# Routing of a mixture of experts: bf16 counts, digit lists, and sixteen experts in one stage

## The chip, the cores and the metric

One Trainium2 chip, one of its cores. The metric is device microseconds of the whole program, the median of several runs; lower is better. The program is a chain of fourteen transformer-like stages over 2048 tokens of width 128; the change touches one of them, the expert-choice layer, which runs twice.

## The reference, cut to what matters

The layer is `x = x + 0.5 * ffn(layernorm(x))`, applied to 2048 tokens, once before and once after an attention layer:

```python
logits = flat_x @ gate_w.T                      # 2048 x 16
scores = softmax(logits, -1).T                  # 16 x 2048
topk_weight, topk_idx = top_k(scores, 256)      # each expert takes its 256 best tokens
xg = flat_x[topk_idx]
g = einsum('ecd,eid->eci', xg, Wg); u = einsum('ecd,eid->eci', xg, Wu)
h = gelu(g) * u
eo = einsum('eci,edi->ecd', h, Wd) * topk_weight[..., None]
flat_out = zeros_like(flat_x).at[topk_idx.reshape(-1)].add(eo.reshape(-1, d))
```

So there are 16 experts with a hidden width of 512, each on 256 tokens. A token may be chosen by several experts, hence the scatter adds.

## The kernel before, in words

Five engines run the same list of stages and meet at a barrier after each one (`Kit.end`; the DVE, ACT, POOL, PE and SP queues all wait for SP). Within a stage they are ordered by semaphores written out by hand; `own.step` makes DVE wait for its own last instruction, `own.did` only counts it. The layer (`L0Ffn.run`) has four parts.

**RouteShared** (a loop over four groups of 512 tokens) computes norm, scores and the shared expert. The change leaves it alone. It keeps the scores in a tile of 128 partitions x 16 token tiles x 16 experts, and writes rows of 128 normalised values and 16 scores to HBM (`n_and_scores`).

**Choose** (line 1622) finds, for each expert, the 256th largest score, by 15 rounds of two bits. A round makes three candidates for each expert (line 1679), compares all scores with each of them into an f32 tile (1681, three instructions of 256 elements), adds up over the 16 token tiles on DVE (1684, 768 elements to 48), adds up over partitions by one f32 matmul with ones (1661), compares the totals with 256 (1687) and takes each candidate that is reached with a predicated copy (1690, three of them). Then two prefix sums over tokens (1648, 1653, bf16 matmuls) turn the mask into a place in the list, 0 to 255, or over 4096 where a token is not chosen.

**Lists** (line 1716) is a loop of two iterations with a barrier after each; one iteration serves eight experts. For each expert, 16 instructions on DVE (1738) compare the places with the numbers 0 to 255, and 32 matmuls with two columns (1754) multiply that by the token numbers. Lines 1743 to 1745 join the halves into the index.

**Experts** (line 1760) is also a loop of two iterations of eight experts, each with a barrier and, on POOL, a drain and `dma_reset` (1807). In an iteration DVE copies the indices (1875), POOL issues all 16 gathers (1791, two per expert, 128 rows of 576 bytes each) and after them the scatters with addition (1801, two per expert). The two scatters of an expert are issued when its output is ready (`expert_out`, made on DVE at 1880) and when all earlier scatters have landed (`added`). SP loads the weights of an expert (1782, 768 KB) into one of two buffers, for expert j once expert j-2 is done. PE turns the rows (1818), multiplies up (1830, 1831) and down (1840) in units of 128 hidden columns, four per expert, with one unit of lead; ACT does the GELU (1871), DVE the product (1893). All these matmuls are f32.

Ahead of the Experts of the second call, SP issues the load of a page of 3.2 MB of weights for the next layer (`to_l1`, line 3180).

Of the kernel before, what the change touches and what calls it, by code (L numbers as in the profile page):

```python
# [1621 lines left out]
class Choose:  # L1622
# [5 lines left out]
    def __init__(self, kit, keep_scores, keep_place):  # L1628
        self.k, self.sc4, self.place = kit, keep_scores, keep_place
        mem = Arena(kit)  # L1630
        self.sc = keep_scores.rearrange("p g t e -> p (g t) e")
        self.low = mem(NE)
        self.cand, self.hit, self.bits = [mem(3, NE) for _ in range(3)]
        self.ge = mem(3, NT, NE)
        self.cnt = mem(3, NE)
# [33 lines left out]
    def vector(self, dve):  # L1669
# [3 lines left out]
        own.did(nc.vector.memset(self.low, 0.0))  # L1673
        low, cand, hit, bits = [v.bitcast(I32) for v in (self.low, self.cand, self.hit, self.bits)]
        for j in range(3):
            own.step(nc.vector.memset(bits[:, j], (j + 1) << (2 * self.ROUNDS - 2)))
        turned = self.ge.rearrange("p j t e -> p j e t")
        for r in range(self.ROUNDS):
            own.step(nc.vector.tensor_tensor(cand, bits, low.unsqueeze(1).to_broadcast([P, 3, NE]), ALU.bitwise_or))
# [11 lines left out]
        own.step(nc.vector.tensor_tensor(self.gt, self.sc, self.low.unsqueeze(1).to_broadcast([P, NT, NE]), ALU.is_gt))  # L1691
        nc.vector.tensor_reduce(self.cnt[:, 0], self.gt.rearrange("p t e -> p e t"), AX.X, ALU.add)\
            .then_inc(k.sem("counted"), 1)
        nc.vector.tensor_tensor(self.flag, self.sc, self.low.unsqueeze(1).to_broadcast([P, NT, NE]), ALU.is_equal)\
# [21 lines left out]
class Lists:  # L1716


    def __init__(self, kit, place, index):
        self.k, self.place, self.index = kit, place, index  # L1720
        mem = Arena(kit)
        self.at = mem(BATCH, NT)
        self.sel = [mem(NT * CAP // 2).bitcast(BF16).rearrange("p (t c) -> p t c", t=NT) for _ in range(2)]
        self.iota = mem(CAP // 2).bitcast(BF16)
        self.tok = mem(NT).bitcast(BF16).rearrange("p (t c) -> p t c", c=2)
        self.num = mem(BATCH * 2)
        self.half = mem(BATCH * 2)

    def vector(self, dve, i):
        k, nc, own = self.k, self.k.nc, self.k.own["dve"]  # L1730
        own.did(nc.vector.tensor_copy(self.iota, k.w("iota256")))
        own.did(nc.vector.tensor_copy(self.tok, k.w("token_parts").rearrange("p (t c) -> p t c", c=2)))
        own.step(nc.vector.tensor_copy(self.at, self.place[:, bass.ds(i * BATCH, BATCH), :]))
        for j in range(BATCH):
            if j >= 2:
                dve.wait_ge(k.sem("listed"), j - 1)
            for t in range(NT):
                ins = nc.vector.tensor_scalar(self.sel[j % 2][:, t, :], self.iota, self.at[:, j, t:t + 1], None,  # L1738
                                              ALU.is_equal)
            ins.then_inc(k.sem("selected"), 1)  # L1740
        dve.wait_ge(k.sem("listed"), BATCH)
        v = k.bank[0][:, 0:BATCH * 4].rearrange("p (a c) -> p a c", c=2)
        own.step(nc.vector.tensor_copy(self.half, v[:, :, 1]))
        own.step(nc.vector.scalar_tensor_tensor(self.num, v[:, :, 0], float(P), self.half, ALU.mult, ALU.add))
        nc.vector.tensor_copy(self.index[:, bass.ds(i * 2 * BATCH, 2 * BATCH)], self.num)

    def tensor(self, pe, i):
        k, nc = self.k, self.k.nc
        for j in range(BATCH):
            pe.wait_ge(k.sem("selected"), j + 1)  # L1750
            for t in range(NT):
                for h in range(2):
                    c = (2 * j + h) * 2
                    ins = nc.tensor.matmul(k.bank[0][:, c:c + 2], self.sel[j % 2][:, t, h * P:(h + 1) * P],
                                           self.tok[:, t, :], start=(t == 0 and h == 0), stop=(t == NT - 1),
                                           skip_group_check=True)
            ins.then_inc(k.sem("listed"), 1)


class Experts:  # L1760


    def __init__(self, kit, index):
        self.k, self.index = kit, index
        mem = Arena(kit)
        self.idx = mem(2 * BATCH).bitcast(U32)
        self.rows = mem(BATCH, 2, NEXT)
        self.w = [mem(WE) for _ in range(2)]
        self.nT = [mem(CAP) for _ in range(2)]
        self.a = [mem(CAP) for _ in range(2)]  # L1770
        self.h = [mem(CAP) for _ in range(2)]
        self.score = mem(BATCH, 2)
        self.out = mem(BATCH, 2, D)

    UNITS = [(j, u) for j in range(BATCH) for u in range(4)]

    def sync(self, sp, i, weights):
        k = self.k
        for j in range(BATCH):
            if j >= 2:  # L1780
                sp.wait_ge(k.sem("down_done"), 4 * (j - 1))
            sp.dma_start(self.w[j % 2], weights[bass.ds(i * BATCH + j, 1)].rearrange("o p n -> p (o n)"))\
                .then_inc(k.sem(f"expert_w{j % 2}"), 16)

    def gpsimd(self, pool, i, n_ext, dst):
        k, nc = self.k, self.k.nc
        pool.wait_ge(k.sem("idx"), 1)
        for j in range(BATCH):
            for h in range(2):
                c = 2 * j + h  # L1790
                nc.gpsimd.indirect_dma_start(self.rows[:, j, h, :], None, n_ext,
                                             bass.IndirectOffsetOnAxis(ap=self.idx[:, c:c + 1], axis=0))\
                    .then_inc(k.sem(f"gathered{j}"), 16)
        n = 0
        for j in range(BATCH):
            pool.wait_ge(k.sem("expert_out"), j + 1)
            for h in range(2):
                c = 2 * j + h
                if h == 0 and n:
                    pool.wait_ge(k.sem("added"), 16 * n)  # L1800
                nc.gpsimd.indirect_dma_start(dst, bass.IndirectOffsetOnAxis(ap=self.idx[:, c:c + 1], axis=0),  # L1801
                                             self.out[:, j, h, :], None, compute_op=ALU.add)\
                    .then_inc(k.sem("added"), 16)
                n += 1
# [1397 lines left out]
```

## Time and profile before

| | |
|---|---|
| median of 3 runs | 4060.29 us (4054.2 to 4066.76) |
| the profiled execution | 4073.22 us, span 4071.4 us |
| PE, DVE, ACT, POOL busy | 72%, 47%, 29%, 12% of the span |
| Choose of the first call | 91 to 167 us from the start of the span |
| Lists of the first call | 167 to 224.65 us, in two iterations |
| Experts of the first call | 224.65 to 375.87 us, in two iterations |
| Choose, Lists, Experts of the second call | 784 to 1072 us |
| chain that ended last | PE 57%, DVE 21%, ACT 8%, DMA 5% |

PE is TensorE, DVE VectorE, ACT ScalarE, POOL GpSimd, SP SyncE; SPq is a queue entry such as a DMA issue. The chain that ended last follows back from the last instruction, at each step to what released it. The granted clock of TensorE is given as a share of full speed: 0.50 is 1.2 GHz, 1.00 is 2.4 GHz. All stages stand one behind the other at barriers, so a stage that gets shorter moves everything behind it.

### The profile page before, as it was taken

How to read it: one execution, taken by the hardware profiler on the slowest of the kernel's cores; microseconds unless marked ns; L12 is line 12 of the kernel's file. 1: busy time of each engine (PE TensorE's matmuls, PEld its weight loads, DVE VectorE, ACT ScalarE, POOL GpSimd, SP SyncE). 2: the span in 40 equal slices, each digit the busy share in tenths (PEclk: the TensorE clock that was granted, in tenths of full speed). 3: DMA queues.
4: the chain of work that ended last, by engine and by line, in shares of the span. 5: the costliest groups of instructions: out<-in, count | busy, mean ns of one | idle time of the engine just before them, and what ended most of it. 6: DMA issues, size and time to landing. Idle time of an engine off the chain costs nothing.

```text
span 4071.4 us, 55034 instructions
## 1 busy us (share of the span) xinstructions
PE 2918.7 (72%) x21448; PEld 2000.1 (49%) x21504; DVE 1896.3 (47%) x5237; ACT 1186.2 (29%) x2070; POOL 480.4 (12%) x484
## 2 busy tenths in 40 slices
PE   4254676526759877686887868868787796887768
PEld 3144454325525655463464545525564562565545
DVE  3833554582374434426553352475425427442442
ACT  2012454201243122423322333242132434322242
POOL 0043211005230100001210000031000003010000
PEclk8577888757879689888886988978698897977988
DMA  3032000105201000010100000101000010100001
GB/s 117 16 95 73 11 5 10 38 0 149 56 0 42 2 1 1 1 38 1 42 2 0 1 1 1 38 0 43 1 1 1 1 38 1 42 2 1 1 1 38
DMA packets 48601, 92.65 MB, mean 23 GB/s; under 512 B 4160, under 2 KB 36928, under 8 KB 46272
## 3 DMA queue, kind: packets, MB, share of 16 engines
q1 hardware_dynamic: 37104, 80.54, 5.6%
q0 software_dynamic: 11264, 8.92, 1.5%
q8 instruction: 156, 2.56, 0.3%
q14 instruction: 77, 0.63, 0.1%
HBM read 78.70 MB, written 12.32 MB: 22 GB/s over the span
## 4 chain that ended last, share of the span: by engine, by line
PE 57%; DVE 21%; ACT 8%; DMA 5%; issue 4%; POOL 2%; SPq 1%; DVEq 1%; POOLq 1%; ACTq 0%; another core or an unknown queue 0%
PE bank L366 10%; PE bank L353 10%; PE bank L311 3%; DMA between<-x_out 3%; DVE arena L1738 2%; PE bank L355 2%; DVE arena L983 2%; DMA between<-arena 1%; PE bank L2063 1%; PE bank L1830 1%; ACT arena L1317 1%; PE bank L1831 1%; PE bank L1840 1%; DVE arena L1684 1%; PE bank L2793 1%
## 5 line engine op out<-in xcount | busy, mean ns | idle before, releaser
L366 PEld LDWEIGHTS bank<-weights_page,arena 128*128 128x128 f32 x3200 | 421.2, 193 | 202.5 <-issue 169.2
L366 PE MATMUL bank<-weights_page,arena 128*128 128x128 f32 x3200 | 427.6, 278 | 9.8 <-DVE arena L410 5.4
L353 PE MATMUL bank<-nT,weights_page 128*128 128x512 f32 x800 | 428.3, 620 | 0.0
L311 PE MATMUL bank<-ident_bf 128*128 128x256 bf16 x1440 | 247.3, 351 | 192.6 <-SPq L115 170.7
L302 POOL TENSOR_TENSOR arena<-arena,weights_sb 128x4 f32<-128x4 f32 x64 | 64.6, 1009 | 2411.6 <-DVE arena L288 1859.7
L532 DVE SCALAR_TENSOR_TENSOR x_res<-bank,arena,x_res 128x128 f32<-128x128 f32 x512 | 143.7, 343 | 349.5 <-PE bank L366 349.5
L311 PEld LDWEIGHTS bank<-ident_bf 128*128 128x128 bf16 x1440 | 175.9, 125 | 257.1 <-issue 203.7
L390 ACT ACTIVATE arena<-bank,weights_sb 128x512 f32<-128x512 f32 x288 | 197.7, 687 | 287.9 <-PE bank L353 287.2
L892 PE MATMUL bank<-arena,weights_sb 128*128 128x512 f32 x128 | 109.4, 950 | 135.8 <-DVE arena L993 135.8
L320 ACT COPY nT<-bank 128x512 f32<-128x512 f32 x60 | 35.1, 585 | 560.6 <-PE bank L314 560.6
L410 DVE SCALAR_TENSOR_TENSOR arena<-bank,weights_page,arena 128x512 f32<-128x512 f32 x128 | 96.1, 750 | 172.8 <-ACT arena L395 156.9
L395 ACT ACTIVATE arena<-bank,weights_page 128x512 f32<-128x512 f32 x128 | 87.8, 686 | 215.1 <-PE bank L355 215.1
L355 PE MATMUL bank<-nT,weights_page 128*128 128x512 f32 x288 | 148.3, 597 | 0.0
L353 PEld LDWEIGHTS bank<-nT,weights_page 128*128 128x128 f32 x800 | 128.6, 199 | 18.4 <-issue 16.5
L1336 ACT ACTIVATE arena<-bank 128x512 f32<-128x512 f32 x192 | 108.5, 596 | 66.5 <-PE bank L1196 62.6
L892 PEld LDWEIGHTS bank<-arena,weights_sb 128*128 128x128 f32 x128 | 27.8, 270 | 202.2 <-DVE arena L993 202.2
L1415 DVE TENSOR_REDUCE arena<-bank 128x2 f32<-128x512 f32 x128 | 82.8, 686 | 84.6 <-PE bank L1156 84.6
L1893 DVE TENSOR_TENSOR arena<-arena,bank 128x256 f32<-128x256 f32 x128 | 53.9, 421 | 142.3 <-PE bank L1840 56.5
L1862 ACT COPY arena<-bank 128x256 f32<-128x256 f32 x32 | 11.9, 372 | 357.0 <-PE bank L1818 357.0
L1661 PE MATMUL bank<-arena,weights_sb 128*128 128x48 f32 x64 | 21.2, 431 | 131.2 <-DVE arena L1684 127.1
L1801 POOL DMA_INDIRECT between<-arena x64 | 99.7, 1558 | 102.2 <-DMA between<-arena 59.4
L983 DVE TENSOR_TENSOR_SCAN arena<-arena 128x514 f32<-128x514 f32 x64 | 108.7, 1699 | 0.3
(525 smaller groups left out, 5897.9 us busy)
## 6 DMA issues: line engine op xcount, KB each, us to landing
arena<-L_experts SPq DMA_DIRECT2D x32, 768.0 KB, 4.5
weights_page<-weights_L3f SPq DMA_DIRECT2D x16, 1024.0 KB, 8.6
weights_page<-weights_L1f SPq DMA_DIRECT2D x20, 788.0 KB, 6.9
x_next<-between SPq DMA_DIRECT2D x18, 256.0 KB, 2.9
weights_sb<-weights_resident SPq DMA_DIRECT2D x7, 609.5 KB, 8.0
between<-x_out SPq DMA_DIRECT2D x12, 256.0 KB, 2.4
weights_page<-weights_first SPq DMA_DIRECT2D x4, 678.0 KB, 9.8
n_and_scores<-arena SPq DMA_DIRECT2D x8, 288.0 KB, 2.4
```

What stands on the lines that cost most here:

```text
L311: nc.tensor.matmul(bank[:, 0:2 * P], k.identb[:, 0:P], k.identb[:, 0:2 * P], start=True, stop=True)
L353: ins = nc.tensor.matmul(k.bank[u % 2][:, :], self.first(u), self.src[:, :], start=True, stop=True)
L355: ins = nc.tensor.matmul(k.bank[2 + u % 2][:, :], self.second(u), self.src[:, :], start=True, stop=True)
L366: ins = nc.tensor.matmul(out, self.h[u % 2][:, t * P:(t + 1) * P], self.down(u), start=(i == 0 and t == 0), stop=last and not self.extra, ...
L390: nc.scalar.activation(self.h[u % 2], k.bank[u % 2][:, :], self.func, **kw)\
L395: nc.scalar.activation(self.a[u % 2], k.bank[u % 2][:, :], self.func, **kw)\
L410: ins = nc.vector.scalar_tensor_tensor(self.h[u % 2], k.bank[2 + u % 2][:, :], self.bias2(u), self.a[u % 2], ALU.add, ALU.mult)
L532: ins = nc.vector.scalar_tensor_tensor(k.x[:, t, :], y[:, t * D:(t + 1) * D], self.probs[:, t, e:e + 1], k.x[:, t, :], ALU.mult, ALU.add)
L892: nc.tensor.matmul(b[4][:, :], k.w("ident"), self.hc[(n - 1) % 2], start=(n == 1), stop=(n == self.N), skip_group_check=True).then_inc(k.s ...
L983: nc.vector.tensor_tensor_scan(self.h[n % 2].rearrange("p b s -> p (b s)"), self.a[n % 3].rearrange("p b s -> p (b s)"), self.v[n % 3].rea ...
L1336: nc.scalar.activation(self.pT[n % 2][:, i * 4 * P:(i + 1) * 4 * P], b[3 + i][:, :], ACT.Exp)\
L1801: nc.gpsimd.indirect_dma_start(dst, bass.IndirectOffsetOnAxis(ap=self.idx[:, c:c + 1], axis=0), self.out[:, j, h, :], None, compute_op=ALU ...
```

## The change

Choose counts on PE: the comparisons are written in bf16, and 16 bf16 matmuls with ones add up over partitions and token tiles at once. The new base of a round is the maximum over reached candidates. Lists becomes one stage: a place is taken as two digits of four bits; for each token tile the one-hot high digits (8 experts x 16) are multiplied by the one-hot low digits (weighted by the row number, or unweighted for each bit of the tile number), 48 matmuls of 128 x 128 x 128 in bf16 for each half of the experts; DVE keeps the diagonal blocks and adds them up, and two small f32 matmuls spread the result. Experts becomes one stage of 16 experts, with five experts' gathers issued ahead and the gather of expert j+5 behind the scatters of expert j; weights have three buffers, units have two units of lead. The constants page of the start loses `token_parts` and `iota256` (288 columns) and gains 681 columns.

```diff
@@ Choose.tensor
-            nc.tensor.matmul(b[r % 2][:, 0:3 * NE], k.w("ones"), self.cnt.rearrange("p j e -> p (j e)"),
-                             start=True, stop=True)\
-                .then_inc(k.sem("total"), 1)
+            for t in range(NT):
+                ins = nc.tensor.matmul(b[r % 2][:, 0:3 * NE].rearrange("p (j e) -> p j e", j=3), self.ones,
+                                       self.ge[:, :, t, :], start=(t == 0), stop=(t == NT - 1))
+            ins.then_inc(k.sem("total"), 1)
@@ Choose.vector
             for j in range(3):
-                own.did(nc.vector.tensor_tensor(self.ge[:, j], self.sc,
-                                                self.cand[:, j].unsqueeze(1).to_broadcast([P, NT, NE]), ALU.is_ge))
-            own.wait()
-            nc.vector.tensor_reduce(self.cnt, turned, AX.X, ALU.add).then_inc(k.sem("counted"), 1)
+                ins = nc.vector.tensor_tensor(self.ge[:, j], self.sc,
+                                              self.cand[:, j].unsqueeze(1).to_broadcast([P, NT, NE]), ALU.is_ge)
+            ins.then_inc(k.sem("counted"), 1)
             own.did(nc.vector.tensor_scalar(bits, bits, 2, None, ALU.logical_shift_right))
             dve.wait_ge(k.sem("total"), r + 1)
-            own.step(nc.vector.tensor_scalar(hit, b[r % 2][:, 0:3 * NE].rearrange("p (j e) -> p j e", j=3),
-                                             float(CAP), None, ALU.is_ge))
-            for j in range(3):
-                own.step(nc.vector.copy_predicated(low, hit[:, j], cand[:, j]))
+            own.step(nc.vector.scalar_tensor_tensor(self.reached[:, r % 2, 0:3, :],
+                                                    b[r % 2][:, 0:3 * NE].rearrange("p (j e) -> p j e", j=3),
+                                                    float(CAP), self.cand, ALU.is_ge, ALU.mult))
+            own.step(nc.vector.tensor_reduce(self.reached[:, 1 - r % 2, 3, :],
+                                             self.reached[:, r % 2].rearrange("p j e -> p e j"), AX.X, ALU.max))
@@ Lists
+    KINDS = [list(range(NT))] + [[t for t in range(NT) if t >> bit & 1] for bit in range(4)]
+    def vector(self, dve):
+        own.step(nc.vector.tensor_copy(whole, self.place[:, :, :]))
+        own.did(nc.vector.tensor_scalar(part, whole, 4, None, ALU.logical_shift_right))
+        own.step(nc.vector.tensor_scalar(whole, whole, 15, None, ALU.bitwise_and))
+        own.did(nc.vector.tensor_copy(self.high, part))
+        own.step(nc.vector.tensor_copy(self.low, whole))
+        digits = k.w("iota16").unsqueeze(1).unsqueeze(1).to_broadcast([P, NT, 8, 16])
+        for half in range(2):
+            for digit, is_digit, made in ((self.low, self.is_low, "lows"), (self.high, self.is_high, "highs")):
+                mine = digit[:, 8 * half:8 * half + 8, :].rearrange("p e t -> p t e").unsqueeze(3)
+                nc.vector.tensor_tensor(is_digit[half], mine.to_broadcast([P, NT, 8, 16]), digits, ALU.is_equal)\
+                    .then_inc(k.sem(made), 1)
+        for half in range(2):
+            dve.wait_ge(k.sem("counted"), half + 1)
+            own.did(nc.vector.tensor_tensor(self.seen[:, 0:4], b[2 * half][:, :]
+                                            .rearrange("p (n e c) -> p n e c", n=4, e=8), own_block[:, 0:4], ALU.mult))
+            own.step(nc.vector.tensor_tensor(self.seen[:, 4], b[2 * half + 1][:, 0:P]
+                                             .rearrange("p (e c) -> p e c", e=8), own_block[:, 4], ALU.mult))
+            own.step(nc.vector.tensor_reduce(self.x[half], self.seen.rearrange("p n e c -> p c (n e)"), AX.X,
+                                             ALU.add))
+            nc.vector.tensor_tensor(self.spread[half], self.x[half].unsqueeze(1).to_broadcast([P, 8, 16]),
+                                    k.w("own_eighth").unsqueeze(2).to_broadcast([P, 8, 16]), ALU.mult)\
+                .then_inc(k.sem("tokens"), 1)
+        dve.wait_ge(k.sem("spread"), 1)
+        nc.vector.tensor_copy(self.index[:, :], b[4][:, 0:2 * NE])
+    def tensor(self, pe):
+            for t in range(NT):
+                high = self.is_high[half][:, t].rearrange("p e c -> p (e c)")
+                for n, tiles in enumerate(self.KINDS):
+                    ...
+                    ins = nc.tensor.matmul(o, high, src[half][:, t].rearrange("p e c -> p (e c)"),
+                                           start=(t == tiles[0] and n in (0, 4)), stop=(t == tiles[-1]),
                                            skip_group_check=True)
@@ Experts
+    AHEAD = 5
+    DEEP = 3
-        self.w = [mem(WE) for _ in range(2)]
+        self.w = [mem(WE) for _ in range(3)]
@@ Experts.sync
-            if j >= 2:
-                sp.wait_ge(k.sem("down_done"), 4 * (j - 1))
+            if j >= 3:
+                sp.wait_ge(k.sem("down_done"), 4 * (j - 2))
@@ Experts.gpsimd
+        for j in range(self.AHEAD):
+            gather(j)
+        for j in range(NE):
             pool.wait_ge(k.sem("expert_out"), j + 1)
+            if j:
+                pool.wait_ge(k.sem("added"), 32 * j)
             for h in range(2):
                 ...
+            if j + self.AHEAD < NE:
+                gather(j + self.AHEAD)
@@ Experts.tensor
-            if n >= 2:
-                pe.wait_ge(k.sem("h_ready"), n - 1)
+            if n >= self.DEEP:
+                pe.wait_ge(k.sem("h_ready"), n + 1 - self.DEEP)
@@ L0Ffn.run
-        with eng.Fori(0, NE // BATCH) as i:
-            if name in ("pe", "dve"):
-                method(self.lists)(eng, i)
-            k.end(eng, name)
+        if name in ("pe", "dve", "act"):
+            method(self.lists)(eng)
+        k.end(eng, name)
```

## Rows read from the trace of the kernel before

**Rows 1.** Stretches: PE, PEld, DVE, ACT, POOL busy; granted clock; DMA share; GB/s
```profile
91.00:167.00 76.00, 14.42 (x64) 11.47 (x64) 58.07 (x166) 0.00 (x0) 0.00 (x0) 0.50 0.17 66
196.00:224.00 28.00, 8.09 (x256) 7.44 (x256) 26.20 (x134) 0.00 (x0) 0.00 (x0) 0.50 0.00 0
```

**Rows 2.** Timeline, one round of Choose: start, us, engine, line, idle before
```profile
96.65 0.21 DVE L1679 TENSOR_TENSOR arena<-arena 128x48 int32<-128x48 int32 x1
96.89 1.10 DVE L1681 TENSOR_TENSOR arena<-route_scores,arena 128x256 f32<-128x256 f32 x3
98.02 1.43 DVE L1684 TENSOR_REDUCE arena<-arena 128x48 f32<-128x768 f32 x1
...
100.21 0.21 DVE L1687 TENSOR_SCALAR arena<-bank 128x48 int32<-128x48 f32 x1 [0.66 <-PE bank L1661]
...
101.09 0.21 DVE L1679 TENSOR_TENSOR arena<-arena 128x48 int32<-128x48 int32 x1
```

**Rows 3.** Timeline, bf16 matmuls on PE: the second prefix of Choose, one expert of Lists
```profile
164.48 1.81 PE L1653 MATMUL bank<-arena 128*128 128x240 bf16 x15
...
200.07 1.01 PE L1754 MATMUL bank<-arena 128*128 128x2 bf16 x32 [5.63 <-DVE arena L1738]
```

**Rows 4.** Groups by line and shape: busy us, mean ns, idle before; long vector operations
```profile
L1993 DVE TENSOR_TENSOR l_taps<-weights_sb 128x2048 f32<-128x2048 f32 x1 | 2.3, 2293 | 0.5 <-SPq L117 0.5
...
L2573 DVE TENSOR_REDUCE arena<-arena 128x128 f32<-128x512 f32 x16 | 15.2, 1009 | 0.1
...
L2500 ACT ACTIVATE arena<-arena 128x2048 f32<-128x2048 f32 x4 | 7.6, 1911 | 1.7 <-SPq L117 1.7
```

**Rows 5.** Timeline, Experts of the first call: start, output ready, POOL, end
```profile
224.65 0.17 DVE L1875 COPY arena<-route_index 128x16 uint32 x1 [0.89 <-SPq L117]
...
242.28 0.60 DVE L1880 TENSOR_SCALAR arena<-bank,arena 128x128 f32<-128x128 f32 x2
...
244.41 0.94 POOL L1791 DMA_INDIRECT arena<-n_and_scores,arena  x1 [0.30 <-issue]
245.66 1.63 POOL L1801 DMA_INDIRECT between<-arena  x1 [0.30 <-issue]
...
260.21 1.55 POOL L1801 DMA_INDIRECT between<-arena  x1 [2.76 <-DMA between<-arena]
...
375.87 1.15 ACT L592 ACTIVATE arena<-weights_page 128x512 f32<-128x512 f32 x2 [16.49 <-SPq L117]
```

**Rows 6.** Chain that ended last, the same stage: start, us, what
```profile
247.59 5.69 DMA between<-arena
...
255.89 3.56 DMA between<-arena
...
369.08 3.30 DMA between<-arena
```

**Rows 7.** Issue to landing over all: scatters (L1801) first, gathers (L1791) second
```profile
DMA to landing us min/median/max: 3.2/3.4/6.1
...
DMA to landing us min/median/max: 2.5/2.6/6.2
```

**Rows 8.** Timeline, weights and PE between two experts, first call, second iteration
```profile
324.36 6.54 SPq L1782 DMA_DIRECT2D arena<-L_experts  x2
...
328.86 0.67 PE L1830 MATMUL bank<-arena 128*128 128x256 f32 x2 [0.52 <-issue]
```

**Rows 9.** Timeline, Experts of the second call: page load, first matmuls, next stage
```profile
917.19 2.05 SPq L3180 DMA_DIRECT2D weights_page<-weights_L1f  x4
...
930.83 1.19 PE L1830 MATMUL bank<-arena 128*128 128x256 f32 x2 [4.89 <-DMA arena<-L_experts]
...
935.28 0.60 PE L1830 MATMUL bank<-arena 128*128 128x256 f32 x2
...
1072.17 0.39 SPq L139 DMA_DIRECT2D x_next<-between  x1
```

**Rows 10.** DMA issues of the page: KB each, median us to landing
```profile
weights_page<-weights_first SPq DMA_DIRECT2D x4, 678.0 KB, 9.8
```

More of the change, by code:

```diff
@@ L1631, in __init__ @@
         self.sc = keep_scores.rearrange("p g t e -> p (g t) e")
[L1632 to L1635, printed above, removed]
+        self.cand, self.bits = [mem(3, NE) for _ in range(2)]
+        self.reached = mem(2, 4, NE)
+        self.ge = mem(3 * NT * NE // 2).bitcast(BF16).rearrange("p (j t e) -> p j t e", j=3, t=NT)
         self.gt, self.fill, self.mask = [mem(NT, NE) for _ in range(3)]
@@ L1672, in vector @@
         own.did(nc.vector.tensor_copy(self.below, k.w("below_")))
-        own.did(nc.vector.memset(self.low, 0.0))
-        low, cand, hit, bits = [v.bitcast(I32) for v in (self.low, self.cand, self.hit, self.bits)]
+        own.did(nc.vector.memset(self.reached[:, 0, 3, :], 0.0))
+        cand, bits = [v.bitcast(I32) for v in (self.cand, self.bits)]
         for j in range(3):
             own.step(nc.vector.memset(bits[:, j], (j + 1) << (2 * self.ROUNDS - 2)))
-        turned = self.ge.rearrange("p j t e -> p j e t")
@@ L1747, in tensor @@
[L1747 to L1755, printed above, removed]
-                                           skip_group_check=True)
-            ins.then_inc(k.sem("listed"), 1)
+        bf = lambda *shape: mem(int(np.prod(shape)) // 2).bitcast(BF16)
@@ new lines, in __init__ @@
+        self.whole, self.part = mem(NE, NT), mem(NE, NT)
+        self.high, self.low = [mem(NE, NT) for _ in range(2)]
+        self.is_high, self.is_low, self.of_row = [[bf(NT, 8, 16).rearrange("p (t e c) -> p t e c", t=NT, c=16)
+                                                   for _ in range(2)] for _ in range(3)]
+        self.seen = mem(5, 8, 16)
+        self.x = [mem(16) for _ in range(2)]
+        self.spread = [mem(8, 16) for _ in range(2)]
+    KINDS = [list(range(NT))] + [[t for t in range(NT) if t >> bit & 1] for bit in range(4)]
@@ new lines, in scalar @@
+    def scalar(self, act):
+        k, nc = self.k, self.k.nc
+        for half in range(2):
+            act.wait_ge(k.sem("lows"), half + 1)
+            nc.scalar.activation(self.of_row[half].rearrange("p t e c -> p (t e c)"),
+                                 self.is_low[half].rearrange("p t e c -> p (t e c)"), ACT.Copy,
+                                 scale=k.w("row_number")).then_inc(k.sem("of_row"), 1)
+    def tensor(self, pe):
+        k, nc, b = self.k, self.k.nc, self.k.bank
+        for half in range(2):
+            pe.wait_ge(k.sem("highs"), half + 1)
+            pe.wait_ge(k.sem("of_row"), half + 1)
+            for t in range(NT):
+                high = self.is_high[half][:, t].rearrange("p e c -> p (e c)")
+                for n, tiles in enumerate(self.KINDS):
+                    if t not in tiles:
+                        continue
+                    src = self.is_low if n else self.of_row
+                    o = b[2 * half + n // 4][:, n % 4 * P:(n % 4 + 1) * P]
+                    ins = nc.tensor.matmul(o, high, src[half][:, t].rearrange("p e c -> p (e c)"),
+                                           start=(t == tiles[0] and n in (0, 4)), stop=(t == tiles[-1]),
+                                           skip_group_check=True)
+            ins.then_inc(k.sem("counted"), 1)
+        for half in range(2):
+            pe.wait_ge(k.sem("tokens"), half + 1)
+            ins = nc.tensor.matmul(b[4][:, 16 * half:16 * half + 16], self.spread[half].rearrange("p h c -> p (h c)"),
+                                   k.w("own_pair"), start=(half == 0), stop=True, skip_group_check=True)
+        ins.then_inc(k.sem("spread"), 1)
```

155 lines of the change are left out of this document (64 added, 91 removed).

## The prediction

> **What bounds the kernel now.** I read the stretches first, then the timeline inside each, then the chain of waits. The layer's three last parts stand twice in the trace, between barriers, so each is priced on its own and its saving goes straight to the end. In Choose DVE is busy 58.07 of 76 us and PE 14.42, at a granted clock of 0.50, the 1.2 GHz level; POOL and ACT do nothing [rows 1]. A round is 101.09 - 96.65 = 4.44 us, one chain of DVE and PE without overlap; the reader is to see that its largest piece is the 1.43 us reduction [rows 2]. In Lists DVE is busy 26.20 of 28 us an iteration, PE only follows; two iterations take from 167 to 224.65, 57.7 us [rows 1, 5]. Experts takes 224.65 to 375.87 = 151.2 us [rows 5]. There the chain of waits goes through the scatters in the first iteration: landing 259.45, next scatter issued 260.21, its pair 1.86 us later, landing 3.56 us after that, a period of 0.75 + 1.86 + 3.56 = 6.17 us [rows 5, 6]. In the second iteration PE sits on that chain too, and pauses 0.52 us at each new expert: the weights were issued at 324.36 and it starts at 328.86, 4.5 us later [rows 8]. So two limits of about 6.2 us an expert lie on top of each other.
>
> **Choose.** Out of a round: the 1.43 us reduction, the f32 matmul pair and its way there and back (99.45 to 100.21, 0.76 us), the 0.21 us comparison and three predicated copies (100.21 to 101.09, 0.88 us). What stays is 98.02 - 96.65 = 1.37 us, candidates and three comparisons; I take a bf16 result to cost what the f32 one does. In come 16 matmuls of 48 columns. Their two ends: fifteen matmuls with 1920 columns together took 1.81 us, 0.94 ns a column, so 768 columns are 0.72 us; 32 of two columns took 1.01 us, 32 ns each for the weight load alone, and if that never overlaps, 16 x 32 ns + 0.72 = 1.23 us [rows 3]. I take 0.95, about half way, as the fifteen already contain their weight loads but with longer columns to hide them under. Semaphores to and fro 0.10, the fused comparison 0.24 as line 1687, and a maximum over 64 elements. The strided reductions took 1.43 us for 768 elements and 1.01 for 512, 1.65 ns an element, which leaves 0.16 fixed: 0.27 + 0.03 us [rows 2, 4]. Sum 1.37 + 0.95 + 0.10 + 0.24 + 0.30 = 2.96 us. Saved 1.48 x 15 = 22 us a call; the bounds, PE at 0.72 or 1.23, make it 26 and 18. The tail trades one reduction of 256 elements (0.16 + 256 x 1.65 ns = 0.58 us) for a cast and 16 matmuls, which I put at nothing. The shift of the bits stays hidden, now under the matmuls.
>
> **Lists.** All 256 comparisons and 512 matmuls of a call go. In comes a chain: a barrier, 0.9 as in rows 5; five conversions of 256 elements in three waits, which I estimate at 1.3 (a comparison of that size is 1.10 / 3 to 0.43 us [rows 2], a plain copy less); four comparisons of 2048 elements on DVE. The trace has one tensor operation of that size, 2.29 us [rows 4], so highs of half 0 are there at 6.5 us and of half 1 at 10.9. ACT's product of 2048 elements takes 1.91 us [rows 4] and lies under DVE's next one. PE does 48 matmuls of 128 columns a half: at 0.94 ns a column 5.8 us each at the 1.2 GHz level. The clock level need not stay: in the second call PE's pairs took 1.19 us from 930.83, out of idleness, and 0.60 from 935.28 [rows 9], so I let the level rise inside half 0, which ends near 11.5, and half 1 near 14.7; at the low level throughout it is 18. Behind it on DVE a 512-element product, a 128-element one, a strided reduction of 640 (0.16 + 640 x 1.65 ns = 1.2 us) and a spread, 2.5 us; two small matmuls, a copy, a barrier, 1.6. Together 19 to 22 us; I take 19.5 and save 38 us a call.
>
> A stride is the doubt here: the digits are read with 64 bytes between experts. If that costs as in the reduction, 1.65 ns an element, a comparison is 3.5 us and the stage 5 us longer, up to 27. The row for 2048 elements and the row for the reduction are both near; I take the first, since each digit is read sixteen times in a row. The Trainium skill ("SBUF — State Buffer", the worked notes on the ports and lines of 16 bytes) says that full bandwidth wants at least two accesses in a row to one line of 16 bytes. By that rule the repeated digits cost nothing extra and the stage is 19.5 us; by the reduction's row it would be 24.5. The trace shows no broadcast read with a stride, so this is not decided here.
>
> **Experts.** Removed: the second iteration's head and the first one's tail. Before, 16 gathers at 1.25 us stood ahead of the first scatter, at 245.66, although the output was ready at 242.88 [rows 5]. Now ten gathers end near 13 us after the start, so the output decides; without DVE's index copy and wait I put the first scatter at 18.0 us. The gathers of expert j+5 go behind the scatters of j. POOL then works 1.86 + 1.55 + 2 x (0.30 + 0.94) = 5.9 us, plus 0.3 to the next issue: 6.2. The landing, at 5.42, plus 0.75 gives 6.17. The two nearly tie; for the weights' traffic I add 0.3, a choice, and take 6.5 for the eleven intervals with gathers, and 6.15 for the four without, which are as before. Floor 6.2; the ceiling is a rival below. In the sum: 18.0 + 11 x 6.5 + 4 x 6.15 + 1.86 + 3.30, and from the last landing, 372.37, to the next stage, 375.87, 3.5 [rows 5, 6]: 122.8 us. Saved 28 us. The second call took 1072.17 - 917.19 = 155.0; its first matmul waits for weights behind the page load, 13.6 us after the start [rows 9], as it still will, so its first scatter is near 24.5 and its sum 129.3: saved 26.
>
> The third weight buffer and the deeper units take away PE's pause. That frees nothing: PE would come to about 5.5 us an expert, under the scatters' 6.2 to 6.5. It only runs ahead, by 1 us an expert, until it meets gathers issued one per scatter; then it waits, four experts ahead of POOL, at no cost. The copy of the scores on DVE goes from under the same cover.
>
> **The rest.** The first page grows by 393 of some 5300 columns, 7%, of a load that everything waits for and that took 9.8 us at the median [rows 10]: +0.8 us.
>
> **Sum.** 2 x 22 + 2 x 38 + 28 + 26 - 1 = 173 us from 4073.2 gives 3900. The profiled execution stood 0.3% above the median of the runs; on 4060.3 the same share makes **3888 us**.
>
> **Rivals.** (a) The gathers hold up the scatters behind them. For: the first scatters after sixteen gathers landed in 5.69 us where later ones took 3.56 [rows 6], and a scatter took up to 6.1 in all [rows 7]. If each of the eleven intervals pays those 2.1 us, 2 x 11 x 2.1 less the 0.3 that I already count: +40, **3928**. Against: the eleven have two gathers, not sixteen, and these have 1.25 us each to move. The Trainium skill ("DMA: Bandwidth & Descriptors", SWDGE vs HWDGE vs iDMA) states that only one software queue is allocated, which is how a gather could stand in a scatter's way at all; rows 6 show the two on one path, and how much of the 2.1 us is the weights' traffic they do not tell.
> (b) The new matmuls of Choose read three pieces of 16 columns, 512 bytes apart, and PE is the bound of the round: each as long as the mean of the fifteen, 1.81 / 15 = 121 ns, makes 1.93 us instead of 0.95, +0.98 x 30 = 29, **3917**. Against: the fifteen themselves read pieces of 16 columns, at 0.94 ns a column.
> (c) Slower than before: the queue under the gathers. With weights, gathers and scatters in flight, each interval waits for two gathers at the longest landing seen, 6.2 us, and then for a scatter at 6.1 instead of 3.4 [rows 7]: +15 us x 22 = 330, **4218**. It decides once an interval grows by 8 us (173 / 22). Against: gathers were issued back to back at 1.25 us, and the scatter behind sixteen of them landed within 5.7.
> (d) The change does not do what it says in Lists: both halves stay at the low clock and the strided read costs: 27 instead of 19.5 us, +15, **3903**.
>
> **How the numbers follow.** The forecast with its own errors (Choose -8 to +8, Lists -2 to +10, Experts -6 to +12, the median of the runs +-8) has 0.70; (d) 0.10; (a) 0.08; (b) 0.04; (c) 0.03; all better than the low end 0.05. The range is 3858 to 3922, which leaves out (a), (c) and the better end, 0.16. What this measurement can tell from no change is 0.3%, 12 us; only (c) is there or beyond, and something unseen: faster 0.95, same 0.02, slower 0.03.
>
> **What would show it.** Choose: a round near 3.0 us with PE idle up to the third comparison. Lists: one stage near 19.5 us with comparisons of 2.3 us; above 3 is the stride. Experts: 16 pairs of scatters 6.2 to 6.6 us apart with two gathers between, PE gapless at first and later waiting for gathers. I am wrong if the interval passes 7 us, or if PE rather than POOL sets it.

## The result and the profile after

The changed kernel took 3896.39 us, median of 4 runs (3893.32 to 3899.83), against 4062.47 us for the kernel before beside it (4 runs, 4054.2 to 4066.76): a ratio of 0.9601, 95% interval 0.9577 to 0.9626. It is 166 us faster; 173 us were forecast, and 3896 lies 8 us above the predicted 3888.

The page of the changed kernel: the span, the busy time of the engines, and the chain that ended last.

```profile
span 3891.5 us, 53406 instructions
...
PE 2887.8 (74%) x21072; PEld 1979.8 (51%) x21128; DVE 1760.5 (45%) x4611; ACT 1191.9 (31%) x2074; POOL 486.4 (12%) x484
...
PE 56%; DVE 19%; ACT 8%; DMA 6%; issue 5%; POOL 3%; SPq 1%; POOLq 1%; DVEq 1%; ACTq 0%; another core or an unknown queue 0%
```

DVE lost 136 us of work, and POOL's share of the chain rose from 2% to 3%. The table sets the stages of the two traces side by side, from the first instruction of a stage or the end of the last to the next stage's first.

| us | before | after | saved | forecast |
|---|---|---|---|---|
| Choose, first call | 75.5 | 50.5 | 25.0 | 22 |
| Lists, first call | 57.7 | 17.6 | 40.1 | 38 |
| Experts, first call | 151.2 | 131.6 | 19.6 | 28 |
| Experts, second call | 155.0 | 137.8 | 17.2 | 26 |
| all three, first call | 284.4 | 199.8 | 84.6 | 88 |
| all three, second call | 287.9 | 207.0 | 80.9 | 86 |

The two calls lose 165.5 us together, which is the difference of the medians. The spans of the two profiled executions differ by 179.9. The other 14 us lie in stages that the change leaves alone (13.4 of them behind the second call). They are taken for the spread between executions: the trace of before was 11 us above its median, and the same stretch behind the second call differs by 13.0 us between two traces of the changed kernel (2985.9 here, 2972.9 in the run that repeats it below).

**Choose.** Timeline of the changed kernel, one round (start, us, engine, line, operation, idle before); it answers to rows 2.

```profile
94.67 0.21 DVE L1680 TENSOR_TENSOR arena<-arena 128x48 int32<-128x48 int32 x1
94.91 1.10 DVE L1682 TENSOR_TENSOR arena<-route_scores,arena 128x256 bf16<-128x256 f32 x3
...
96.06 0.69 PEld L1662 LDWEIGHTS bank<-arena 128*128 128x128 bf16 x16 [2.10 <-DVE arena L1682]
96.06 0.82 PE L1662 MATMUL bank<-arena 128*128 128x48 bf16 x16 [1.97 <-DVE arena L1682]
96.92 0.21 DVE L1688 SCALAR_TENSOR_TENSOR arena<-bank,arena 128x48 f32<-128x48 f32 x1 [0.82 <-PE bank L1662]
97.17 0.26 DVE L1691 TENSOR_REDUCE arena<-arena 128x16 f32<-128x64 f32 x1
97.46 0.21 DVE L1680 TENSOR_TENSOR arena<-arena 128x48 int32<-128x48 int32 x1
```

A round is 97.46 - 94.67 = 2.79 us instead of 4.44. The comparisons cost 1.10 us with a bf16 result as with an f32 one, the maximum over 64 elements 0.26 as worked out, and the sixteen matmuls 0.82 us: they hide most of their weight loads (0.69 us) under each other, nearer to the lower bound, 0.72, than the 0.95 taken.

**Lists.** Rows of the stage in the timeline of the changed kernel, first call; the last one, from its groups by shape, is a reduction of another stage.

```profile
142.21 0.29 DVE L1743 CAST arena<-route_place 128x256 int32<-128x256 f32 x1 [0.53 <-SPq L117]
...
143.60 8.90 DVE L1752 TENSOR_TENSOR arena<-arena,weights_page 128x2048 bf16<-128x2048 f32 x4
145.92 2.00 ACT L1773 ACTIVATE arena<-arena,weights_page 128x2048 bf16<-128x2048 bf16 x1 [63.77 <-DVE arena L1752]
...
148.15 4.12 PE L1789 MATMUL bank<-arena 128*128 128x128 bf16 x48 [7.16 <-DVE arena L1752]
...
152.55 2.85 PE L1789 MATMUL bank<-arena 128*128 128x128 bf16 x48 [0.28 <-DVE arena L1752]
...
156.37 1.22 DVE L1761 TENSOR_REDUCE arena<-arena 128x16 f32<-128x640 f32 x1
...
158.62 0.19 DVE L1767 CAST route_index<-bank 128x32 uint32<-128x32 f32 x1 [0.70 <-PE bank L1795]
...
L1351 DVE TENSOR_REDUCE arena<-arena 128x80 f32<-128x640 f32 x4 | 3.3, 819 | 20.5 <-ACT arena L1297 20.5
```

The four comparisons take 8.90 us, 2.2 us each, no more than the 2.29 us of rows 4: the stride of 64 bytes between digits costs nothing here, where each digit is read sixteen times in a row. The reduction reads each of its 640 elements once, 64 bytes apart, and takes 1.22 us, 1.65 ns an element again; one of the same size whose elements lie one behind the other takes 0.82 us (L1351, 80 sums of eight instead of 16 sums of forty). The Trainium skill ("SBUF — State Buffer", Door 1: The DMA port swizzle) says that full bandwidth needs two or more accesses in a row to a line of 16 bytes. Both cases agree with it, the comparison at 2.2 us and the reduction at 1.22.

The first 48 matmuls took 4.12 us and the second 48 took 2.85: the granted clock rose inside the first half, as the prediction let it. In the second call it did not: there the clock is 0.50 from 755.8 to 761.1 us, the first half takes 5.3 us, and the stage 18.5 instead of 17.6.

**Experts.** POOL's own instructions in the changed kernel, one interval with gathers that is free of a wait for a landing, one that is not, and one without gathers.

```profile
194.41 1.62 POOL L1846 DMA_INDIRECT between<-arena,route_index  x1 [0.78 <-DMA between<-arena,route_index]
196.33 1.57 POOL L1846 DMA_INDIRECT between<-arena,route_index  x1 [0.30 <-issue]
198.20 1.02 POOL L1834 DMA_INDIRECT arena<-n_and_scores,route_index  x1 [0.30 <-issue]
199.53 0.98 POOL L1834 DMA_INDIRECT arena<-n_and_scores,route_index  x1 [0.31 <-issue]
200.82 1.62 POOL L1846 DMA_INDIRECT between<-arena,route_index  x1 [0.30 <-issue]
...
207.24 1.62 POOL L1846 DMA_INDIRECT between<-arena,route_index  x1 [0.30 <-issue]
...
216.13 1.62 POOL L1846 DMA_INDIRECT between<-arena,route_index  x1 [2.77 <-DMA between<-arena,route_index]
...
274.10 1.55 POOL L1846 DMA_INDIRECT between<-arena,route_index  x1 [2.38 <-DMA between<-arena,route_index]
...
279.91 1.55 POOL L1846 DMA_INDIRECT between<-arena,route_index  x1 [2.40 <-DMA between<-arena,route_index]
```

From 194.41 to 200.82 POOL never rests: four issues and their gaps are 6.41 us. A scatter that follows a gather takes 1.62 us and a gather that follows a scatter 1.02; in rows of one kind it was 1.55 and 0.94 [rows 5]. From 207.24 to 216.13 a landing took 6.16 us and the interval is 8.89. Without gathers it is 5.81. Over the eleven intervals with gathers the mean is (256.06 - 179.64) / 11 = 6.95 us; 7.05 in the second call. 6.5 was forecast.

The end of the stage, in the chains of the two kernels; first the kernel before (372.41 is where the last landing of rows 6 ends), then the changed one. Columns: start, us, what.

```profile
372.41 2.67 POOLq L1807
```

```profile
281.76 3.17 DMA between<-arena,route_index
284.96 5.29 POOLq L1853
...
290.93 1.16 ACT arena L592 x2
```

Lines 1807 and 1853 are the same `pool.drain()`. It takes 2.67 us at the end of an iteration with 32 indirect DMAs, and 5.29 us at the end of the stage with 64. (POOLq is POOL's own sequencer.)

### The profile page after: what moved, and what is told of

It is laid out like the page before. It is cut to its first block, busy times and chain, and to the rows that moved or that the text cites. A ratio compares the mean times of both kernels' runs of the same rounds, so it can differ in the third digit from the quotient of the medians.

```text
span 3891.5 us, 53406 instructions
## 1 busy us (share of the span) xinstructions
PE 2887.8 (74%) x21072; PEld 1979.8 (51%) x21128; DVE 1760.5 (45%) x4611; ACT 1191.9 (31%) x2074; POOL 486.4 (12%) x484
## 3 DMA queue, kind: packets, MB, share of 16 engines
q0 software_dynamic: 11264, 8.92, 1.5%
## 4 chain that ended last, share of the span: by engine, by line
PE 56%; DVE 19%; ACT 8%; DMA 6%; issue 5%; POOL 3%; SPq 1%; POOLq 1%; DVEq 1%; ACTq 0%; another core or an unknown queue 0%
PE bank L366 10%; PE bank L353 10%; PE bank L311 3%; DMA between<-x_out 3%; PE bank L355 2%; DVE arena L983 2%; DMA between<-arena,route_index 2%; POOL between L1846 2%; PE bank L2106 1%; PE bank L314 1%; PE bank L2836 1%; ACT arena L919 1%; ACT arena L1317 1%; PE bank L1228 1%; PE bank L2800 1%
## 5 line engine op out<-in xcount | busy, mean ns | idle before, releaser
L1139 PE MATMUL bank<-ident_bf,arena 128*128 128x128 bf16 x416 | 46.9, 277 | 89.4 <-ACT arena L1306 56.7
L1846 POOL DMA_INDIRECT between<-arena,route_index x64 | 101.6, 1587 | 68.2 <-DMA between<-arena,route_index 35.4
L1012 POOL TENSOR_TENSOR arena<-arena 128x512 f32<-128x512 f32 x64 | 79.8, 1247 | 137.2 <-DVE arena L973 136.9
```

## The experiments

Each ran beside the kernel before on one chip. The ratio with its interval is to that kernel.

**One part at a time.** Three kernels, each the kernel before with one class of the change and what calls it.

```diff
 class Choose: / class Lists: / class Experts:
-    (the one of the kernel before)
+    (the one of the changed kernel)
```

> The kernel before with the new Choose only. Theory: the three parts stand behind barriers and their savings add up. In the trace of the change a round takes 2.79 us instead of 4.44, so 1.65 x 15 = 25 us a call, 50 us in all: about 4013, ratio 0.988. Rival: Choose's saving is partly given back by the stages behind it (a colder PE, transfers that are hidden no more): under 40 us.

> The kernel before with the new Lists only. Theory: one stage of 17.3 us instead of 57.7, 40 us a call, 80 in all, less 1 for the larger first page: about 3983, ratio 0.981. Rival: the savings do not add up and this one is under 70 us.

> The kernel before with the new Experts only. Theory: what is left of the 166 us once 50 and 79 are taken off, 37 us: about 4025, ratio 0.991, which is 17 us less than the 54 that were forecast for this part, from POOL's interval (6.95 us instead of 6.5), a later first scatter and a drain that is twice as long. Rival: the part gains the forecast 54 us and one of the other two gains less.

Measured: Choose alone 4012.12 us, 0.9845 (0.9825 to 0.9865); Lists alone 3998.15, 0.9808 (0.9789 to 0.9826); Experts alone 4028.89, 0.9894 (0.9877 to 0.9910). They take off 1.55, 1.92 and 1.06%, together 4.5%. The whole change took off 4.0% (3.7 to 4.2) when first measured and 4.5% (4.2 to 4.8) when measured again below. So the parts add up as far as these runs can tell. Choose alone gained more than expected: 0.988 lies outside its interval, and the medians differ by 62 us where its two Choose stages give 50. Nothing here explains the other 12 us; they are as large as the spread seen above. The stages in the traces tell more: with Choose alone it takes 50.5 us from 92.11, and Lists alone 18 us, both as in the full change. Experts alone gains 1.06% (0.90 to 1.23), 43 us and not the forecast 54, whose 1.33% lies above its interval. In its trace, from the first gather to the next stage it is 132.8 and 136.7 us in the two calls against 150.5 and 154.1 before, 35 us together, and its intervals with gathers have means of 7.01 and 6.97 us. So the miss is in Experts and not in what the parts do to each other.

**All gathers ahead.**

```diff
-    AHEAD = 5
+    AHEAD = 16
```

> The changed kernel with all sixteen experts' gathers ahead of the first scatter. Theory (POOL's own issue time sets the interval where gathers stand between scatters): the fifteen intervals come down to about 6.2 us, 11 x 0.7 = 8 us less a call, but the first scatter waits for 32 gathers at 1.25 us, 41 us after the start instead of 20.3: +13 a call, about 3922. Rival (the weights' traffic stretches the landing, gathers or not): the intervals stay near 6.9 and it is +20 a call, about 3937.

Measured: 3909.26 us, 0.961 (0.9586 to 0.9634). The ratio does not tell it from the change as first measured (0.9601), only from its repetition below (0.9553); the trace does. The first scatter of the first call comes 40.2 us after the first gather (19.4 in the change). From POOL's timeline of this kernel:

```profile
201.01 1.63 POOL L1846 DMA_INDIRECT between<-arena,route_index  x1 [0.30 <-issue]
...
207.04 1.55 POOL L1846 DMA_INDIRECT between<-arena,route_index  x1 [2.52 <-DMA between<-arena,route_index]
...
213.25 1.55 POOL L1846 DMA_INDIRECT between<-arena,route_index  x1 [2.80 <-issue]
```

The intervals are 5.8 to 6.2 us but for one of 8.42 in each call, although the weights are loaded as ever. POOL now has 2.5 us of rest in each. The first interval, right behind all 32 gathers, is 6.03 us. From the first gather to the last scatter it is 132.1 and 131.2 us in the two calls, against 119.7 and 125.7. So the interval is first of all POOL's own issue time, and the gathers are worth their place between the scatters: they cost 0.5 us an interval there over the landing, and 2.5 us an expert ahead of everything.

The one long interval shows what stretches a landing. First the change, then this kernel: the landing that POOL waits for, from the chain (start, us), and the load of weights nearest to it, from the timeline.

```profile
209.17 6.16 DMA between<-arena,route_index
210.25 0.33 SPq L1825 DMA_DIRECT2D arena<-L_experts  x1
```

```profile
226.81 5.81 DMA between<-arena,route_index
227.97 0.33 SPq L1825 DMA_DIRECT2D arena<-L_experts  x1
```

In both a load of 768 KB was issued 1.1 to 1.2 us behind the scatter, and in the second no gather was in flight any more.

**No weights after the third.**

```diff
-        for j in range(NE):
-            if j >= 3:
-                sp.wait_ge(k.sem("down_done"), 4 * (j - 2))
+        for j in range(3):
             sp.dma_start(self.w[j % 3], ...)
@@ tensor
-                pe.wait_ge(k.sem(f"expert_w{j % 3}"), 16 * (j // 3 + 1))
+                pe.wait_ge(k.sem(f"expert_w{j % 3}"), 16)
```

> The changed kernel loads only the first three experts' weights and uses them for all sixteen, so the other thirteen experts' results are not the reference's. Theory (of the 6.95 us interval, POOL's own four issues are 6.42, and the rest is the weights' traffic delaying a landing): every interval with gathers is 6.42, 5.8 us less a call, about 3885. Rival (the gathers in the queue ahead delay the landing): the intervals of 7 to 9 us stay and the time with them.

Measured: 3874.65 us, 0.9519 (0.9488 to 0.955). Ten of the eleven intervals of the first call are 6.40 to 6.43 us, one is 7.38, and the mean of eleven is 6.50. POOL's timeline of this kernel:

```profile
192.22 1.62 POOL L1844 DMA_INDIRECT between<-arena,route_index  x1 [0.30 <-issue]
...
198.62 1.62 POOL L1844 DMA_INDIRECT between<-arena,route_index  x1 [0.30 <-issue]
...
205.04 1.62 POOL L1844 DMA_INDIRECT between<-arena,route_index  x1 [0.30 <-issue]
...
211.45 1.62 POOL L1844 DMA_INDIRECT between<-arena,route_index  x1 [0.30 <-issue]
```

The gathers stand in the queue as before and hold nothing up, so the rival is out. Of the 6.95 us, 6.42 are POOL's issues with their gaps, and some 0.45 the landings that the weights' transfers stretch; what made the one interval of 7.38 is open.

**Two weight buffers, and two with one unit of lead.**

```diff
-        self.w = [mem(WE) for _ in range(3)]
+        self.w = [mem(WE) for _ in range(2)]
@@ sync
-            if j >= 3:
-                sp.wait_ge(k.sem("down_done"), 4 * (j - 2))
+            if j >= 2:
+                sp.wait_ge(k.sem("down_done"), 4 * (j - 1))
@@ the second of the two kernels only
-    DEEP = 3
+    DEEP = 2
```

> The changed kernel with two weight buffers instead of three. Theory (the prediction's: the third buffer frees nothing, since PE at 6.2 to 6.5 us an expert stays under POOL's 6.95): the time is the same within 5 us, perhaps 1 us less a call, as two loads instead of three stand in the first gathers' way. Rival: the third buffer carries part of the gain, PE falls behind POOL and it is 10 us or more longer.

Measured: 3912.96 us, 0.9601 (0.9576 to 0.9627). Here too the trace decides, and the expectation of no difference missed: the intervals of the first call are 7.1 to 7.8 us but for the last two, and from the first gather to the last scatter it is 127.6 and 134.7 us, against 119.7 and 125.7 in the change and 121.3 and 122.0 in its repetition below. In this kernel's timeline POOL waits for DVE's output, and PE for weights at each new expert:

```profile
218.76 1.62 POOL L1846 DMA_INDIRECT between<-arena,route_index  x1 [1.01 <-DVE arena L1926]
...
221.05 0.67 PE L1876 MATMUL bank<-arena 128*128 128x256 f32 x2 [1.61 <-issue]
...
226.07 1.62 POOL L1846 DMA_INDIRECT between<-arena,route_index  x1 [1.21 <-DVE arena L1926]
...
228.57 0.67 PE L1876 MATMUL bank<-arena 128*128 128x256 f32 x2 [1.82 <-issue]
```

The weights that PE takes up at 221.05 were issued at 216.63, 4.4 us before; the pause is 1.6 to 1.8 us, where it was 0.52 before the change [rows 8]. One unit of PE takes 1.31 us, and 0.52 + 1.31 = 1.83: with two units of lead PE comes to the new expert's weights one unit earlier, and they do not.

> The changed kernel with two weight buffers and one unit of lead on PE, both as before the change; POOL's order of gathers and scatters stays the changed one. Theory: with two buffers PE pauses at each new expert until its weights land, 4.5 us after they are issued; two units of lead make PE ask 1.3 us earlier, which is why two buffers alone gave intervals of 7.2 to 7.5 us. With one unit of lead the pause is 0.5 us again, PE takes 6.2 to 6.4 us an expert and POOL's order (6.4 to 7 us) bounds: the same time as the change within 5 us. Rival: the weights' landing is slower beside the gathers, PE needs 7 us or more all the same: 8 us a call more, ratio about 0.964.

Measured: 3890.10 us, 0.9555 (0.9527 to 0.9584), with the changed kernel beside it at 0.9553. From the first gather to the last scatter 116.6 and 121.5 us, if anything less than the change's. PE pauses 0.2 to 1.9 us at a new expert in this trace, and most intervals are 6.4 us. The third buffer only pays for the deeper lead, and the two together gain the program nothing; three buffers with one unit of lead were not run.

**Drains inside the waits.**

```diff
             if j + self.AHEAD < NE:
                 gather(j + self.AHEAD)
+            else:
+                pool.drain()
```

> The changed kernel with a drain of POOL behind the scatters of each of the last five experts, where POOL only waits for the landing. Theory (a drain costs some 83 ns for each DMA issued since the last one: 2.67 us after 32, 5.28 after 64): the first of them takes 4.5 us, of which 2.5 lie in the wait, and the last one shrinks to under 0.5: 2.5 to 3 us less a call. Rival (the drain's cost does not fall with an earlier drain): 2 to 3 us more at each of five places, 10 us or more a call.

Measured: 3891.94 us, 0.9563 (0.9537 to 0.9589). The chain of this kernel around its first drain and at the end:

```profile
254.91 1.63 POOL between L1846
256.54 1.88 POOLq L1852
258.42 5.11 issue
...
264.26 1.56 POOL between L1846
...
287.71 0.05 POOLq L1855
```

The drain at the end fell from 5.29 to 0.05 us, and the first one, behind 56 DMAs, put its interval at 9.35 us instead of 6.33; the later ones made theirs 0.1 to 0.2 longer. That is the theory: the cost goes by the DMAs since the last drain. But of 5.3 us 3.0 came back in the first drain and 0.9 behind the others, the last of which ended 0.4 us later than the landing alone in the change. From the first gather to the next stage it is 129.8 us in the first call (130.7 in the change) and 138.5 in the second (136.9), where the first scatter was late; the repetition of the change has 132.5 and 133.1. No gain stands.

**Eight experts ahead, and the third load later.**

```diff
-    AHEAD = 5
+    AHEAD = 8
@@ the second kernel instead: sync
             if j >= 3:
                 sp.wait_ge(k.sem("down_done"), 4 * (j - 2))
+            elif j == 2:
+                sp.wait_ge(k.sem("gathered1"), 32)
```

> The changed kernel with eight experts' gathers ahead instead of five. Theory (POOL's issue time bounds the intervals, and POOL idles 6.9 us ahead of the first scatter): six more gathers, 7.5 us, fill that idle time and delay the first scatter by 0.6 to 1 us; three intervals fall from 6.95 to about 5.9. 2 to 3 us less a call, ratio to the kernel before about 0.958 to 0.959. Rival (landing under traffic sets the intervals): no change or 1 us more a call.

> The changed kernel with the load of the third expert's weights issued only when the second expert's gathers have landed. Theory (three loads at once hold up the first gathers, which landed 5.84 us after the issue instead of 4.6): the first scatter of the first call comes 0.5 to 1 us earlier; 1 to 2 us in all, which the ratio cannot tell; the trace can. Rival: the first gathers are held up by two loads as by three: nothing moves.

Measured: eight ahead 3899.70 us, 0.9577 (0.955 to 0.9603); from the first gather to the last scatter 119.3 and 124.0 us. There were three gather intervals fewer, but the eight left had a mean of 7.22 us. Inconclusive. With the later load 3892.65 us, 0.9568 (0.954 to 0.9595); in its chain the first gathers land in 4.42 us:

```profile
162.65 4.42 DMA arena<-n_and_scores,route_index
```

In the change the same piece is 5.84 us, and 6.14 in its repetition. So a third load at once does hold up the first gathers, by 1.4 us or more; but the first scatter came 19.6 us after the first gather, against 19.4 and 20.4 in the two traces of the change, so the time shows nothing of it. The clock took it back. PE in the stretches from its first matmul to the rise of the clock and from there to the first scatter, first the change, then this kernel (start:end, us; PE busy; granted clock; DMA share; GB/s):

```profile
167.60:171.40 3.80, 3.31 (x8) 0.51 0.31 86
171.40:179.60 8.20, 8.20 (x51) 1.00 0.18 55
```

```profile
167.10:174.10 7.00, 6.53 (x17) 0.51 0.50 167
174.10:180.70 6.60, 6.60 (x43) 1.00 0.20 67
```

With the later load PE began 1.4 us earlier after the gathers' issue and stayed at the lower level 3.2 us longer: its first matmul to the first scatter is 13.6 us instead of 12.0.

**The change again, and a combination.** The change ran again as it is; the edit is that of the combination.

```diff
-    AHEAD = 5
+    AHEAD = 7
@@ gpsimd
         for j in range(self.AHEAD):
             gather(j)
+        pool.drain()
@@
+            if j in (9, 12):
+                pool.drain()
@@ and the later third load, as above
```

> The changed kernel itself, unchanged, beside the others on one chip: ratio to the kernel before 0.960, as measured first.

> The changed kernel with seven experts' gathers ahead, the third load of weights behind the second expert's gathers, and drains of POOL behind the first gathers and behind the scatters of experts 9 and 12. Theory: two intervals fall from 6.95 to 5.9 (2 us), the first scatter is up to 1 us earlier, and of the 5.3 us drain at the end 1.2 go under the wait for the first output and 2 under the landings: 4 to 5 us a call, 8 to 10 in all below the change, about 0.2%. Rival: gains under landings are lost to later landings, under 3 us in all.

Measured: the change 3884.95 us, 0.9553 (0.9524 to 0.9581); the combination 3883.02, 0.9538 (0.9511 to 0.9565). The expected 0.960 lies outside the change's new interval: from one series of runs to another the ratio of the same kernel moved by 0.5%, so ratios of different series are not compared more closely than that. In the combination the final drain took 0.53 us, with six DMAs since the last one, but the intervals with gathers rose to a mean of 7.4 us in the first call, and the first scatter came 22.6 us after the first gather: its output was ready at 177.89, and POOL, in the drain behind fourteen gathers, issued it at 181.51. It cannot be told from the change. No kernel that still loads all weights can be told to beat the changed one.

## Why the prediction was right

The time fell inside the range with the help of luck: Experts gained 17 us less than forecast, more than the 12 us of error allowed for it, and Choose and Lists gained some 9 more than theirs.

**What bounds**: held. The stages stand behind barriers, and what they lost the program lost: 165.5 us in the traces, 166 in the medians.

**Choose**: 25 us a call instead of 22. The only term off was the sixteen matmuls, 0.82 us for 0.95, and the way there and back.

**Lists**: 40 for 38 in the first call, 39 in the second. The chain had the forecast order and lengths: 8.90 us of comparisons, the clock rising inside the first half in the first call, the reduction at 1.22 us. The second half took 2.85 us; 3.2 were taken. In the second call the clock rose behind the first half, which cost 0.9 us. Rivals (b) and (d) did not happen.

**Experts**: 37 us in both calls instead of 54, the step that was mis-sized. Three terms carry the first call's 8.8 us. The interval: 6.95 us for 6.5, eleven times, +4.9. The prediction's floor of 6.2 used rows of one kind of DMA after another; alternating, the four issues take 1.62, 1.57, 1.02 and 0.98 us, 0.2 more together, and with four gaps of 0.30 that is 6.4, which the run without weights shows to be the floor. The rest is weights' loads that meet a scatter; the 0.3 chosen for them was too little. The end: 6.0 us for 3.5, +2.5. The prediction carried the old tail over, though it has a drain in it whose length goes by the DMAs of the stage; it believed one of two drains gone, and only moved it. The start: the first scatter at 20.3 us for 18.0, +2.3. Of the chain to it 1.4 is the gathers' landing behind a third load, shown by the run that delays that load, but there the clock also rose later, and the scatter came no earlier; the rest is only argued: the second expert's rows are now turned and one more unit is done ahead of the first output. The four last intervals were 0.75 us shorter together. In the second call the same terms are +6.0, +2.6, +0.9 and -1.0. The prediction's own sign of being wrong there, an interval beyond 7 us, was met by the mean of the second call, 7.05, and just missed by that of the first, 6.95; that POOL sets it held.

**The third buffer and the deeper lead**: they gained nothing, as said, but not for the reason given. The prediction took them for a spare that only lets PE run ahead of POOL. PE does come to the forecast 5.5 us an expert. Two buffers with one unit of lead are as fast; two buffers with two units cost 6 to 13 us a call, by which trace of the change they are set beside. One half of the edit makes up for what the other half costs.

**Rival (a)**, the gathers in the scatters' way: refuted by the run without weights, where all gathers are in the queue and ten intervals in eleven are POOL's issue time, and by the run with all gathers ahead, where the interval behind 32 of them is 6.03 us. What the landing of 5.69 us in rows 6 showed was then traffic of weights; those rows hold scatters alone and could not show the two on one path. The Trainium skill ("DMA: Bandwidth & Descriptors", SWDGE vs HWDGE vs iDMA) says that one software queue is allocated. The profile agrees, as it lists one, q0, with 11264 packets; the queue is just not what is short. Rival (c) was never near: the longest interval in the two traces of the changed kernel was 8.97 us, and it decides from 14.5 on, the forecast 6.5 and 8.

**The rest**: the larger first page does not show. Choose begins at 91.15 us instead of 91.47, and between 89.5 and 95.3 in the other traces.

## What to carry to other kernels

When work is woven into a wait on an engine that issues DMAs, add up that engine's own issue times first, in the order in which they will stand; here they became the bound at 6.4 us while the landing alone would have allowed 5.9. A stage's tail is not a constant when two stages are merged: look at what in it counts the stage's work. And a deeper lead asks for its operands earlier, so price it together with the buffers that have to meet it.

## What the runs showed of the hardware

A drain of POOL behind indirect DMAs that have all landed costs 83 to 88 ns for each one issued since the last drain (128 rows each): 0.53 us after 6, 2.67 after 32, 5.29 after 64. An earlier drain takes its share off the later one, which ended at 0.05 us. Issued while DMAs were still in flight, it took longer than that rate gives, counted from the end of the last issue: 5.1 us behind 56, and 1.8 to 2.0 behind 2, about the time until the landing. An indirect DMA costs POOL about 0.07 us more to issue when the one before it was of the other kind (1.62 for 1.55 us a scatter, 1.02 for 0.94 a gather).

What stretched the landing of a scatter was a load of 768 KB issued close to it: the longest took 6.16 us with a load 1.1 us behind it, and 5.81 us with one 1.2 us behind it and no gather in flight, against 3.2 us at the least. Of the 32 scatters that POOL waited for in the change, ten took more than 4 us, and each of these had a load issued within 1.5 us of it. In the run without loads four of 32 still did, up to 4.8 us, which is open.
